# The rope's sum on VectorE instead of POOL, and four operations at other places, in a fused transformer layer on one Trainium2 core

## The chip, the core and the metric

The kernel runs on one core of a Trainium2 chip, as one launch. TensorE (PE) multiplies and writes PSUM; VectorE (DVE), ScalarE (ACT) and POOL (GpSimd) work on SBUF, the first two on PSUM as well; SyncE (SP) issues most of the transfers. Each engine has its own list of instructions and they meet in semaphores. The metric is the device time of the launch in microseconds (us); lower is better.

## What is computed

```python
# x: (8, 256, 1024) fp32, 8 samples of 256 tokens
def cond(x, ids, W, Wr, A, B):            # linear layer + gated LoRA of 8 experts, 2 chosen per token
    logits = x @ Wr.T + one_hot(ids) * 5.0
    gates  = softmax over the top 2 of logits
    return x @ W.T + 2.0 * ((x @ A.T) * gates) @ B

def attn(h, Wqkv, Wo):                    # 32 q heads, 8 k/v heads, 128 wide, causal
    q, k, v = split(h @ Wqkv.T)
    q, k = rope(q), rope(k)               # [x1*c - x2*s, x1*s + x2*c]
    return softmax(causal(q @ k.T / sqrt(128))) @ v @ Wo.T

def cond2(x, ids, W, b, As, Bs):          # linear layer + one LoRA adapter per sample
    return x @ W.T + b + 2.0 * (x @ As[ids]) @ Bs[ids]

def ffn(x, W_base, b_base, W_gate, W_thr, b_thr, A, B):   # linear layer + thresholded mixture of LoRA
    gate = softmax(x @ W_gate.T); thr = sigmoid(x @ W_thr + b_thr) / 8
    w = relu(gate - thr); w = w / sum(w)
    return x @ W_base.T + b_base + 2.0 * ((x @ A.T) * w) @ B

x = x + attn(cond(x, ...), Wqkv, Wo)
x = x + ffn(cond2(x, ...), ...)
```

## The kernel before

Every matrix product is done three times on fp32r operands: each fp32 value is split into a high part (`hi`, a cast on ScalarE) and the rest (`lo`, a subtraction on VectorE), and `product` (L693 to L695) adds hi x hi, hi x lo and lo x hi. So each tile that goes into a matmul costs ScalarE one cast and VectorE one subtraction: weights in `split_hi` and `split_lo` (`w_sb`), activations in the other `..._hi` and `..._lo`.

First, in three rounds (`form`), the second layer's weights are multiplied out; VectorE and ScalarE copy the banks out (`formed_out`, into `on_way`, L1034 and L1390), SyncE stores them (`store_formed`) and loads the next operands. Among it `form_bias` (L1373) reduces ten tiles of rows: each waits for its row's load, and SyncE's load of the next row waits for it (`row_done`).

Then the 2048 tokens go through in four chunks of 512 (two samples). A chunk is `cond`, `first_group` (q, k, v and scores of the first k/v head and its 4 q heads; the two are called `pre`), seven bodies (one for each further k/v head; the last of them with `last=True`, its scores earlier), `last_group` and `second` (`post`). A body projects q, k, v of its head in six tiles of 24 matmuls, and between their halves attends for the head before it: six blocks (`attend`), each three matmuls of `v_tok` with the probabilities `p_t` (hi, ScalarE, L1057) and `probs_low` (lo, VectorE, `moved_lo`, L1421). Then it projects with Wo and makes the scores for the next softmax. `write_o_hi` and `write_o_lo` (L1069, L1444) take a finished block of attention output out of its bank `ob`, and the fifth attend (of the block that uses that bank next) waits for the second of them.

The rope of a tile of k or q: ScalarE copies the halves crosswise out of PSUM (`rope_swap`, `swap`, L1041 and L1042); VectorE multiplies with cosine and sine (`rope_products`, L1396 into `turn`, which frees the bank, and L1398 into `swap`); POOL adds the two (`write_rope_sum`, L1323); ScalarE casts (`write_rope_hi`, L1047) and VectorE subtracts (`write_rope_lo`, L1404). There are five ropes in `first_group` and in each body, 160 in all. POOL's only other work is `normalise`, the division of the probabilities by their sum. The probabilities are transposed by VectorE in blocks of 32 (`turn_probs`, L1415) and through memory by SyncE (`move_out`, `move_in`).

What stands in which order is written by hand, engine by engine; no scheduler changes it. A wait at the head of an engine's list holds all behind it. Tiles of weights run through a ring of 5; `mm` has two banks, used in turn, and a projection waits until its bank was read (`mm_read`).

Of the kernel before, what the change touches and what calls it, by code (L numbers as in the profile page):

```python
# [27 lines left out]
ALU = mybir.AluOpType  # L28
# [5 lines left out]
KT = D // P  # L34
# [16 lines left out]
RING = 5  # L51
# [17 lines left out]
ROW_TILES = KT + 2  # L69
# [119 lines left out]
def build(nc, x_in, stream, w2_rows, u_cols, u_rows, b2, adapters_a, adapters_b, gate_w, consts, biases, ids, out):  # L189
    ctx = ExitStack()  # L190
    with ctx:
# [801 lines left out]
        def _(act):  # L993
# [139 lines left out]
            def body(sec, last=False):  # L1133

                act.wait_ge(mm_ready, sec.value("mm_ready", 0))
                split_hi(sec, 4)
                rope_swap(sec, 0, 0)
                moved_hi(sec, 0)
                split_hi(sec, 5)
                moved_hi(sec, 1)  # L1140
                write_rope_hi(sec, 0, 0)
                rope_swap(sec, 1, 1)
                moved_hi(sec, 2)
                split_hi(sec, 6)
                write_rope_hi(sec, 1, 1)
                moved_hi(sec, 3)
                write_o_hi(sec, 0)
                rope_swap(sec, 2, 2)
                moved_hi(sec, 4)
                moved_hi(sec, 5)  # L1150
                split_hi(sec, 7)
                write_rope_hi(sec, 0, 2)
                write_o_hi(sec, 1)
                rope_swap(sec, 3, 3)
                write_o_hi(sec, 2)
                split_hi(sec, 8)
                write_rope_hi(sec, 1, 3)
                rope_swap(sec, 4, 4)
                write_o_hi(sec, 3)
                write_rope_hi(sec, 0, 4)  # L1160
                split_hi(sec, 9)
                act.wait_ge(mm_ready, sec.value("mm_ready", 6))
                split_hi(sec, 10)
                if last:
                    early_scores(sec)
                    return
                act.wait_ge(mm_ready, sec.value("mm_ready", 8))
                split_hi(sec, 11)
                v_hi(sec)
                act.wait_ge(mm_ready, sec.value("mm_ready", 10))  # L1170
                split_hi(sec, 12)
                softmax_exp(sec, 0)
                softmax_exp(sec, 1)
                softmax_exp(sec, 2)
                act.wait_ge(mm_ready, sec.value("mm_ready", 12))
                split_hi(sec, 13)
                softmax_exp(sec, 3)
# [130 lines left out]
        @block.gpsimd  # L1308
        def _(pool):
            def normalise(sec):  # L1310
                for n in range(CS * QT):
                    b, qt = n // QT, n % QT
                    pool.wait_ge(rsum_ready, sec.value("rsum_ready", n + 1))
                    pool.sem_inc(passed, 1)
                    for h in range(HG):
                        pr = keys_of(n, h)
                        last = nc.gpsimd.tensor_scalar(pr, pr, rsum[:, n, h:h + 1], 1.0, ALU.mult, ALU.mult)  # L1317
                    last.then_inc(p_ready, 1)

            def write_rope_sum(sec, k):  # L1320
                s = k % 2
                pool.wait_ge(t2_ready, sec.value("t2_ready", k + 1))
                nc.gpsimd.tensor_tensor(turn[:, s, :], turn[:, s, :], swap[:, s, :], ALU.add  # L1323
                                        ).then_inc(rope_sum, 1)

            with pool.Fori(0, CHUNKS) as c:
                pre = Section("pre", c)
                for k in range(5):
                    write_rope_sum(pre, k)
                normalise(pre)  # L1330
                with pool.Fori(0, BODIES) as g:
                    sec = Section("body", c, g)
                    for k in range(5):
                        write_rope_sum(sec, k)
                    normalise(sec)


# [1 line left out]
        def _(dve):  # L1339
# [52 lines left out]
            def rope_products(sec, n, k):  # L1392
                s = n % 2

                dve.wait_ge(xs_ready, sec.value("xs_ready", k + 1))
                nc.vector.tensor_tensor(by_sample(turn[:, s, :]), by_sample(mm[:, s, :]), cos, ALU.mult  # L1396
                                        ).then_inc(mm_read, 1)
                nc.vector.tensor_tensor(by_sample(swap[:, s, :]), by_sample(swap[:, s, :]), sin, ALU.mult  # L1398
                                        ).then_inc(t2_ready, 1)

            def write_rope_lo(sec, s, k):
                dve.wait_ge(rope_hi, sec.value("rope_hi", k + 1))
# [248 lines left out]
            def body(sec, last=False):  # L1651
# [14 lines left out]
                rope_products(sec, 2, 2)  # L1666
                moved_lo(sec, 4)
                moved_lo(sec, 5)
                split_lo(sec, 7)
                write_rope_lo(sec, 0, 2)  # L1670
                write_o_lo(sec, 1)
                rope_products(sec, 3, 3)
                write_o_lo(sec, 2)
                split_lo(sec, 8)
# [41 lines left out]
            def early_scores(sec):  # L1716

                add_projection(sec, 0, 6)
                softmax_low(sec, 0, 0)
                softmax_max(sec, 0, 0)  # L1720
                split_lo(sec, 10)
                softmax_low(sec, 1, 0)
                softmax_max(sec, 1, 0)
                add_projection(sec, 1, 6)
                softmax_max(sec, 2, 0)
                softmax_max(sec, 3, 0)
                softmax_rsum(sec, 0)
                softmax_low(sec, 4, 0)
                softmax_max(sec, 4, 0)
                add_projection(sec, 2, 6)  # L1730
                softmax_rsum(sec, 1)
                turn_probs(sec, 0, 4)
                softmax_low(sec, 5, 0)
                softmax_max(sec, 5, 0)
                turn_probs(sec, 1, 4)
                softmax_max(sec, 6, 0)
                add_projection(sec, 3, 6)
                softmax_max(sec, 7, 0)
                softmax_rsum(sec, 2)
                split_lo(sec, 11)  # L1740
                add_projection(sec, 4, 6)
                softmax_rsum(sec, 3)
                turn_probs(sec, 2, 4)
                v_lo(sec, 7)
                add_projection(sec, 5, 6)
                turn_probs(sec, 3, 4)
                moved_lo(Section("post", sec.c), 0)
                add_projection(sec, 6, 6)

            def add_projection(sec, i, first_out, tokens=slice(0, CHUNK)):  # L1750
# [3 lines left out]
                                        ).then_inc(mm_read, 1)  # L1754

            def last_group(sec, before):
                moved_lo(sec, 1)
                moved_lo(sec, 2)
                write_o_lo(sec, 0)
                write_o_lo(sec, 1)  # L1760
                add_projection(before, KT - 1, 6)
# [121 lines left out]
            for m in range(3 * KT):  # L1883
# [12 lines left out]
                    write_x_lo(KT, KT - 1)  # L1896
                if m == 2 * KT + 5:
                    split_lo(Section("pre", 0), 0)
                if j == KT - 1:
                    for k in range(KT):  # L1900
                        if k % 2 or c == 2:
                            formed_out(c, k)
                    if c < 2:
                        for n in range(3):
                            write_u_lo(c + 1, n)
                if 4 <= m < 4 + RING or KT + 4 <= m < KT + 4 + ROW_TILES - RING:
                    form_bias(m - 4 if m < KT + 4 else m - KT - 4 + RING)
            for t in (2, 3):
                split_lo(Section("pre", 0), t)
            dve.wait_ge(const_loaded, 16 * N_CONST)  # L1910
# [106 lines left out]
```

## Time and profile before

| | us |
|---|---|
| median of 3 runs | 2668.34 (2667.86 to 2670.57) |
| profiled execution | 2667.07 |
| its span in the trace | 2665.3 |
| TensorE busy | 2640.9 (99%) |
| VectorE busy | 1831.4 (69%) |
| ScalarE busy | 1231.8 (46%) |
| POOL busy | 512.8 (19%), 246.6 of it in L1323 |

The granted clock of TensorE is 1.00 of full speed. Matmuls are pipelined, so a record of one overlaps the next. An engine's idle time before an instruction is put down to the semaphore that ended it. The three parts of a tile's path (ScalarE, VectorE, TensorE) are read at the same place of the timeline, in us from the span's start.

### The profile page before, as it was taken

What the parts mean: (1) busy time and instruction counts of PE and PEld (TensorE: products, weight loads), DVE (VectorE), ACT (ScalarE), POOL (GpSimd) and SP (SyncE); (2) the same over time, 40 slices, a digit from 0 to 9 for tenths busy, and PEclk for the clock granted to TensorE, in tenths of its full rate; (3) what the DMA queues carried; (4) which work ended last, traced back from release to release, by engine and by line L of the source; (5) the groups of instructions that cost most, each with busy time, mean ns of one, the idle gap of its engine ahead of it and who ended that gap; (6) DMA issues with size and microseconds to landing.
All of it is one profiled execution on the core that took longest, in us unless ns stands there. A gap on an engine that the chain in (4) does not pass through costs nothing.

```text
span 2665.3 us, 40420 instructions
## 1 busy us (share of the span) xinstructions
PE 2640.9 (99%) x12624; PEld 2218.6 (83%) x12624; DVE 1831.4 (69%) x3588; ACT 1231.8 (46%) x2489; POOL 512.8 (19%) x676
## 2 busy tenths in 40 slices
PE   8999999999999999999999999999999999999999
PEld 7988888888888888888888888888888888888887
DVE  4447777777745777777754777777774577777775
ACT  3335545555324555555423554555532455555542
POOL 0003222223002222222100322222300222222210
PEclk9999999999999999999999999999999999999999
DMA  7543444444542444444344344444454244444434
GB/s 277 182 155 131 140 153 137 135 140 132 170 153 98 151 144 144 152 137 142 114 152 147 130 141 151 137 135 140 132 167 154 94 156 143 142 147 147 139 115 143
DMA packets 238371, 386.36 MB, mean 145 GB/s; under 512 B 22576, under 2 KB 150960, under 8 KB 237744
## 3 DMA queue, kind: packets, MB, share of 16 engines
q1 hardware_dynamic: 226592, 356.44, 40.3%
q10 hardware_dynamic: 11664, 28.49, 3.1%
q8 instruction: 61, 1.00, 0.2%
q14 instruction: 54, 0.44, 0.0%
HBM read 312.41 MB, written 73.47 MB: 145 GB/s over the span
## 4 chain that ended last, share of the span: by engine, by line
PE 92%; DVE 3%; issue 2%; DMA 1%; SPq 1%; ACT 1%; POOL 1%; ACTq 0%; DVEq 0%; POOLq 0%
PE mm L693 24%; PE mm L694 24%; PE mm L695 24%; PE ob L693 3%; PE ob L695 3%; PE ob L694 3%; PE ptb L693 2%; PE ptb L694 2%; PE ptb L695 2%; PE sc L702 1%; PE sc L703 1%; SPq L594 1%; PE ob L698 1%; DVE probs_low L1421 1%; PE sc L693 1%
## 5 line engine op out<-in xcount | busy, mean ns | idle before, releaser
L693 PE MATMUL mm<-hid,w_sb 128*128 128x512 f32 (+1 forms) x1776 | 690.1, 389 | 10.2 <-DVE hid L1365 6.8
L694 PE MATMUL mm<-hid,w_sb 128*128 128x512 f32 (+1 forms) x1776 | 689.0, 388 | 0.0
L695 PE MATMUL mm<-hid,w_sb 128*128 128x512 f32 (+1 forms) x1776 | 689.0, 388 | 0.0
L1345 DVE TENSOR_TENSOR w_sb<-w_raw_sb,w_sb 128x1024 fp32r<-128x1024 f32 x395 | 531.5, 1348 | 42.5 <-ACT w_sb L997 36.2
L997 ACT CAST w_sb<-w_raw_sb 128x1024 fp32r<-128x1024 f32 x395 | 412.5, 1048 | 298.3 <-PE mm L695 261.7
L1323 POOL TENSOR_TENSOR turn<-turn,swap 128x512 f32<-128x512 f32 x160 | 246.6, 1541 | 1353.1 <-DVE swap L1398 1353.1
L693 PE MATMUL mm<-wide,w_sb 128*128 128x512 f32 (+1 forms) x1240 | 464.9, 375 | 0.6
L694 PE MATMUL mm<-wide,w_sb 128*128 128x512 f32 (+1 forms) x1240 | 463.7, 374 | 0.0
L695 PE MATMUL mm<-wide,w_sb 128*128 128x512 f32 (+1 forms) x1240 | 462.1, 373 | 0.0
L1317 POOL TENSOR_SCALAR probs<-probs,rsum 128x128 f32<-128x128 f32 (+1 forms) x512 | 266.0, 539 | 700.9 <-DVE rsum L1483 700.6
L693 PEld LDWEIGHTS mm<-hid,w_sb 128*128 128x128 f32 x1776 | 333.6, 188 | 79.5 <-DVE w_sb L1866 6.8
L695 PEld LDWEIGHTS mm<-hid,w_sb 128*128 128x128 f32 x1776 | 333.7, 188 | 68.3
L694 PEld LDWEIGHTS mm<-hid,w_sb 128*128 128x128 f32 x1776 | 333.8, 188 | 67.7
L1076 ACT ACTIVATE probs<-probs,nmax 128x128 f32<-128x128 f32 (+1 forms) x512 | 227.2, 445 | 218.6 <-DVE nmax L1478 218.1
L695 PEld LDWEIGHTS mm<-wide,w_sb 128*128 128x128 f32 x1240 | 233.6, 188 | 42.0
L693 PEld LDWEIGHTS mm<-wide,w_sb 128*128 128x128 f32 x1240 | 234.1, 189 | 40.6 <-issue 3.1
L694 PEld LDWEIGHTS mm<-wide,w_sb 128*128 128x128 f32 x1240 | 234.1, 189 | 36.0
L1396 DVE TENSOR_TENSOR turn<-mm,cst 128x512 f32<-128x512 f32 x160 | 110.2, 689 | 193.3 <-ACT swap L1042 192.4
L1753 DVE TENSOR_TENSOR acc<-mm,acc 128x512 f32<-128x512 f32 x224 | 154.3, 689 | 116.1 <-PE mm L695 114.8
L1041 ACT COPY swap<-mm 64x512 f32<-64x512 f32 x160 | 93.6, 585 | 210.8 <-PE mm L695 208.5
L1047 ACT CAST wide<-turn 128x512 fp32r<-128x512 f32 x128 | 79.7, 622 | 207.2 <-POOL turn L1323 207.2
L1421 DVE TENSOR_TENSOR probs_low<-probs,p_t 128x512 fp32r<-128x512 f32 x192 | 161.8, 856 | 6.0 <-ACT p_t L1057 5.9
(288 smaller groups left out, 3445.8 us busy)
## 6 DMA issues: line engine op xcount, KB each, us to landing
w_raw_sb<-stream SPq DMA_DIRECT2D x369, 512.0 KB, 3.7
turned_rows<-turned SPq DMA_DIRECT2D x64, 512.0 KB, 2.8
probs<-turned_rows SPq DMA_DIRECT2D x256, 128.0 KB, 3.1
w_raw_sb<-formed SPq DMA_DIRECT2D x36, 512.0 KB, 4.5
turned_rows<-turned SPq DMA_DIRECT2D x64, 256.0 KB, 2.1
probs<-turned_rows SPq DMA_DIRECT2D x256, 64.0 KB, 2.5
acc<-x ACTq DMA_DIRECT2D x4, 2048.0 KB, 8.2
v_rows<-v_raw SPq DMA_DIRECT2D x32, 256.0 KB, 2.0
```

The source lines that it names most:

```text
L693: nc.tensor.matmul(bank, w_hi_ap, x_hi_ap, start=start, stop=False, skip_group_check=True)
L694: nc.tensor.matmul(bank, w_hi_ap, x_lo_ap, start=False, stop=False, skip_group_check=True)
L695: return nc.tensor.matmul(bank, w_lo_ap, x_hi_ap, start=False, stop=stop, skip_group_check=True)
L997: nc.scalar.copy(w_sb[:, s, 0, :] if dst is None else dst, w_raw_sb[:, s, :]).then_inc(w_hi[s], 1)
L1041: nc.scalar.copy(swap[0:P // 2, s, :], mm[P // 2:P, s, :])
L1076: last = nc.scalar.activation(pr, pr, ACT.Exp, bias=nmax[:, n, h:h + 1], scale=SCALE, accum_out=rowsum[:, n, h:h + 1])
L1317: last = nc.gpsimd.tensor_scalar(pr, pr, rsum[:, n, h:h + 1], 1.0, ALU.mult, ALU.mult)
L1323: nc.gpsimd.tensor_tensor(turn[:, s, :], turn[:, s, :], swap[:, s, :], ALU.add).then_inc(rope_sum, 1)
L1345: nc.vector.tensor_tensor(lo, w_raw_sb[:, s, :], f(hi), ALU.subtract).then_inc(w_lo[s], 1)
L1396: nc.vector.tensor_tensor(by_sample(turn[:, s, :]), by_sample(mm[:, s, :]), cos, ALU.mult).then_inc(mm_read, 1)
L1421: nc.vector.tensor_tensor(probs_low[:, b, qt, kt, :], probs[:, b, qt, kt, :, :].rearrange("p h j -> p (h j)"), f(p_place(i)), ALU.subtract ...
L1753: nc.vector.tensor_tensor(acc[:, i, tokens], mm[:, n % 2, tokens], acc[:, i, tokens], ALU.add).then_inc(mm_read, 1)
```

## The change

The sum of the rope's two products moves from POOL to VectorE, right behind the products, with a wait for the second of them. In the bodies `write_o(1)` goes ahead of the cast of the second q (ScalarE) and ahead of the split of tile 7 and the low half of that q (VectorE). In the last body and `last_group` the first three `moved_lo` of the last head move: 0 ahead of the last transposes, 1 and 2 right behind them and ahead of an addition. In the forming part the reduction of row tile 8 goes ahead of the round's copies.

```diff
@@ ScalarE, body
                 split_hi(sec, 7)
+                write_o_hi(sec, 1)
                 write_rope_hi(sec, 0, 2)
-                write_o_hi(sec, 1)
                 rope_swap(sec, 3, 3)
@@ POOL
-            def write_rope_sum(sec, k):
-                s = k % 2
-                pool.wait_ge(t2_ready, sec.value("t2_ready", k + 1))
-                nc.gpsimd.tensor_tensor(turn[:, s, :], turn[:, s, :], swap[:, s, :], ALU.add
-                                        ).then_inc(rope_sum, 1)
-
             with pool.Fori(0, CHUNKS) as c:
                 pre = Section("pre", c)
-                for k in range(5):
-                    write_rope_sum(pre, k)
                 normalise(pre)
                 with pool.Fori(0, BODIES) as g:
                     sec = Section("body", c, g)
-                    for k in range(5):
-                        write_rope_sum(sec, k)
                     normalise(sec)
@@ VectorE, rope_products
                                         ).then_inc(t2_ready, 1)
+                dve.wait_ge(t2_ready, sec.value("t2_ready", k + 1))
+                nc.vector.tensor_tensor(turn[:, s, :], turn[:, s, :], swap[:, s, :], ALU.add).then_inc(rope_sum, 1)
@@ VectorE, body
                 moved_lo(sec, 5)
+                write_o_lo(sec, 1)
                 split_lo(sec, 7)
                 write_rope_lo(sec, 0, 2)
-                write_o_lo(sec, 1)
                 rope_products(sec, 3, 3)
@@ VectorE, early_scores
                 add_projection(sec, 5, 6)
+                post = Section("post", sec.c)
+                moved_lo(post, 0)
                 turn_probs(sec, 3, 4)
-                moved_lo(Section("post", sec.c), 0)
+                moved_lo(post, 1)
+                moved_lo(post, 2)
                 add_projection(sec, 6, 6)
@@ VectorE, last_group
-                moved_lo(sec, 1)
-                moved_lo(sec, 2)
                 write_o_lo(sec, 0)
@@ VectorE, forming rounds
+                if KT + 4 <= m < KT + 4 + ROW_TILES - RING:
+                    form_bias(m - KT - 4 + RING)
                 if j == KT - 1:
                     for k in range(KT):
                         if k % 2 or c == 2:
...
-                if 4 <= m < 4 + RING or KT + 4 <= m < KT + 4 + ROW_TILES - RING:
-                    form_bias(m - 4 if m < KT + 4 else m - KT - 4 + RING)
+                if 4 <= m < 4 + RING:
+                    form_bias(m - 4)
```

The built lists show it at three places. VectorE in a body, from the third rope's products to the fourth's, before (L1421 writes `probs_low`, L1345 is the split of tile 7, L1404 the low half of q, L1444 `write_o_lo`):

```order
L1396 TENSOR_TENSOR turn<-mm,cst 128x512
L1398 TENSOR_TENSOR swap<-swap,cst 128x512
L1420 REGISTER_ALU
L1421 TENSOR_TENSOR probs_low<-probs,p_t 128x512
L1420 REGISTER_ALU
L1421 TENSOR_TENSOR probs_low<-probs,p_t 128x512
L1345 TENSOR_TENSOR w_sb<-w_raw_sb,w_sb 128x1024
L1404 TENSOR_TENSOR wide<-turn,wide 128x512
L1442 REGISTER_ALU
L1444 TENSOR_TENSOR wide<-ob,wide 128x4x128
```

The same place after the change, where L1391 is the sum and L1436 `write_o_lo`:

```order
L1386 TENSOR_TENSOR turn<-mm,cst 128x512
L1388 TENSOR_TENSOR swap<-swap,cst 128x512
L1391 TENSOR_TENSOR turn<-turn,swap 128x512
L1412 REGISTER_ALU
L1413 TENSOR_TENSOR probs_low<-probs,p_t 128x512
L1412 REGISTER_ALU
L1413 TENSOR_TENSOR probs_low<-probs,p_t 128x512
L1434 REGISTER_ALU
L1436 TENSOR_TENSOR wide<-ob,wide 128x4x128
L1335 TENSOR_TENSOR w_sb<-w_raw_sb,w_sb 128x1024
L1396 TENSOR_TENSOR wide<-turn,wide 128x512
```

The sum is new in it, and `write_o_lo` has passed the split and the low half of q.

VectorE at the end of the last body, before (L1753 is an addition of a projection, L1415 the transposes):

```order
L1436 TENSOR_TENSOR v_tok<-v_raw,v_tok 128x512
L1752 REGISTER_ALU
L1753 TENSOR_TENSOR acc<-mm,acc 128x512
L1415 STREAM_TRANSPOSE turned<-probs 128x4x4x32 x2
L1420 REGISTER_ALU
L1421 TENSOR_TENSOR probs_low<-probs,p_t 128x512
L1752 REGISTER_ALU
L1753 TENSOR_TENSOR acc<-mm,acc 128x512
L1420 REGISTER_ALU
L1421 TENSOR_TENSOR probs_low<-probs,p_t 128x512
L1420 REGISTER_ALU
L1421 TENSOR_TENSOR probs_low<-probs,p_t 128x512
```

The same place after the change, where L1748 is the addition and L1407 the transposes:

```order
L1428 TENSOR_TENSOR v_tok<-v_raw,v_tok 128x512
L1747 REGISTER_ALU
L1748 TENSOR_TENSOR acc<-mm,acc 128x512
L1412 REGISTER_ALU
L1413 TENSOR_TENSOR probs_low<-probs,p_t 128x512
L1407 STREAM_TRANSPOSE turned<-probs 128x4x4x32 x2
L1412 REGISTER_ALU
L1413 TENSOR_TENSOR probs_low<-probs,p_t 128x512
L1412 REGISTER_ALU
L1413 TENSOR_TENSOR probs_low<-probs,p_t 128x512
L1747 REGISTER_ALU
L1748 TENSOR_TENSOR acc<-mm,acc 128x512
```

The first `probs_low` has passed the transposes, the other two the second addition.

VectorE at the end of the second forming round, before (two reductions stand as two rows each):

```order
L1373 ISA probs,formed_bias<-probs 128x1024
L1373 ISA formed_bias 128x1
L1390 COPY on_way_59<-ob 128x384
L1390 COPY on_way_61<-ptb 128x384
L1390 COPY on_way_63<-sc 128x384
L1390 COPY on_way_57<-mm 128x384
L1365 TENSOR_TENSOR hid<-acc,hid 128x272 x3
L1373 ISA probs,formed_bias<-probs 128x1024
L1373 ISA formed_bias 128x1
```

The same place after the change, where L1363 is the reduction and L1380 the copies:

```order
L1363 ISA probs,formed_bias<-probs 128x1024
L1363 ISA formed_bias 128x1
L1363 ISA probs,formed_bias<-probs 128x1024
L1363 ISA formed_bias 128x1
L1380 COPY on_way_59<-ob 128x384
L1380 COPY on_way_61<-ptb 128x384
L1380 COPY on_way_63<-sc 128x384
L1380 COPY on_way_57<-mm 128x384
```

The second reduction has passed four copies and three splits.

## Rows read from the trace of the kernel before

**Rows 1.** The page, part 1: busy us (share of the span) xinstructions, each engine.
```profile
PE 2640.9 (99%) x12624; PEld 2218.6 (83%) x12624; DVE 1831.4 (69%) x3588; ACT 1231.8 (46%) x2489; POOL 512.8 (19%) x676
```
**Rows 2.** TensorE's waits: who waited for whom: us in total, times, longest us.
```profile
PE ob L693 <- DVE wide L1444: 5.3, 4, 1.4
...
PE ob L693 <- DVE probs_low L1421: 2.0, 8, 0.3
```
**Rows 3.** Timeline, end of forming (start us, us, engine, ...), and issues (KB, us to landing).
```profile
87.82 0.33 SPq L516 DMA_DIRECT2D probs<-u_rows  x1
...
95.40 1.22 DVE L1373 CUSTOM_DVE_ANT_0 probs<-probs 128x1024 f32<-128x1024 f32 x1
...
98.46 3.71 SPq L547 DMA_DIRECT2D formed<-on_way  x6
...
102.01 0.48 ACT L1034 COPY on_way<-mm 128x384 f32<-128x384 f32 x1 [7.00 <-DMA formed<-on_way]
...
102.55 0.39 PE L693 MATMUL mm<-hid,w_sb 128*128 128x272 f32 x1 [2.76 <-ACT on_way L1034]
...
w_raw_sb<-stream SPq DMA_DIRECT2D x369, 512.0 KB, 3.7
```
**Rows 4.** Timeline, first body of the first chunk: VectorE, ScalarE, TensorE.
```profile
243.09 2.32 DVE L1345 TENSOR_TENSOR w_sb<-w_raw_sb,w_sb 128x1024 fp32r<-128x1024 f32 x1
...
248.42 2.38 DVE L1421 TENSOR_TENSOR probs_low<-probs,p_t 128x512 fp32r<-128x512 f32 x2
250.73 1.21 DVE L1345 TENSOR_TENSOR w_sb<-w_raw_sb,w_sb 128x1024 fp32r<-128x1024 f32 x1
...
252.47 0.68 DVE L1444 TENSOR_TENSOR wide<-ob,wide 128x512 fp32r<-128x512 f32 x1
...
250.29 0.62 ACT L1047 CAST wide<-turn 128x512 fp32r<-128x512 f32 x1 [0.98 <-POOL turn L1323]
...
253.20 0.50 PE L693 MATMUL ob<-p_t,v_tok 128*128 128x512 f32 x1 [1.33 <-DVE wide L1444]
```
**Rows 5.** Timeline, first chunk's last seam: VectorE, ScalarE, TensorE.
```profile
666.86 1.31 DVE L1415 STREAM_TRANSPOSE turned<-probs 128x512 f32<-128x512 f32 x2 [0.38 <-POOL probs L1317]
...
669.26 1.28 DVE L1421 TENSOR_TENSOR probs_low<-probs,p_t 128x512 fp32r<-128x512 f32 x2
...
667.86 1.14 ACT L1057 CAST p_t<-probs 128x512 fp32r<-128x512 f32 x2 [1.79 <-DMA probs<-turned_rows]
...
668.87 0.49 PE L693 MATMUL ob<-p_t,v_tok 128*128 128x512 f32 x1 [0.34 <-DVE probs_low L1421]
...
669.99 0.50 PE L693 MATMUL ob<-p_t,v_tok 128*128 128x512 f32 x1 [0.17 <-DVE probs_low L1421]
```
**Rows 6.** Groups of VectorE (xcount | busy us, mean ns | idle before), and its timeline in the gates.
```profile
L1398 DVE TENSOR_TENSOR swap<-swap,cst 128x512 f32<-128x512 f32 x160 | 108.8, 680 | 0.0
...
140.50 0.42 DVE L1547 TENSOR_TENSOR probs<-probs 128x256 f32<-128x256 f32 x1
140.95 0.43 DVE L1548 TENSOR_TENSOR probs<-probs 128x256 f32<-128x256 f32 x1
```
**Rows 7.** Timeline, scores of the first chunk's `pre`: VectorE, TensorE.
```profile
219.35 0.69 DVE L1404 TENSOR_TENSOR wide<-turn,wide 128x512 fp32r<-128x512 f32 x1
...
220.19 0.37 PE L702 MATMUL sc<-k_t,wide 128*128 128x256 f32 x1
```
**Rows 8.** Timeline, first attend of the first body: VectorE, TensorE.
```profile
236.28 0.79 DVE L1421 TENSOR_TENSOR probs_low<-probs,p_t 128x512 fp32r<-128x512 f32 x1
...
237.54 0.39 PE L695 MATMUL mm<-hid,w_sb 128*128 128x512 f32 x1
237.77 0.39 PE L693 MATMUL ob<-p_t,v_tok 128*128 128x512 f32 x1
```
**Rows 9.** Timeline, a regular body: VectorE's second rope, TensorE's weight load behind it.
```profile
301.94 0.68 DVE L1396 TENSOR_TENSOR turn<-mm,cst 128x512 f32<-128x512 f32 x1
...
303.54 0.19 PEld L693 LDWEIGHTS mm<-hid,w_sb 128*128 128x128 f32 x1
```

## The prediction

> **What bounds the kernel now.** I began with the busy times: TensorE is busy for 99% of the span [rows 1]. A change on the other engines can win only TensorE's idle time, so the waits of TensorE's matmuls came next [rows 2]. Two kinds return in every chunk: four waits for `wide` of L1444 (5.3 us, the longest 1.4) and eight for `probs_low` (2.0 us). A third stands alone in the part that forms the second layer's weights, 2.76 us behind `on_way` of L1034 [rows 3]. Then I took the timeline of each place, to see which engine or transfer holds the last link. They follow place by place.
>
> A stall costs more than its idle time. Matmuls of 512 columns last 0.39 us in the record, but start every 0.23 us [rows 8], so 0.16 us is overlap that a stall loses. The first one after a stall lasts 0.50 [rows 4], since its successor comes 0.1 us late. I charge idle time + 0.26: 5.3 + 4 x 0.26 = 6.4 us for the four, 2.0 + 8 x 0.26 = 4.1 us for the eight, 2.76 + 0.26 = 3.0 us for the one.
>
> **Part 1, `form_bias` ahead of the copies at the end of a forming round.** The reduction of row tile 8 runs at 95.40, behind four copies and three splits of VectorE. Only its end lets SyncE's list go on: the load of row tile 9, three loads of `acc`, then the stores of `formed`, the first issued at 98.46. The copy at 102.01 on ScalarE waited 7.00 us for that store to land, and TensorE waited for that copy until 102.55 [rows 3]. After the change the reduction starts when its row has landed. The load was issued at 87.82, and 512 KB take a median 3.7 us [rows 3], so at about 91.5, which is 3.9 us earlier. SyncE's loads and stores come forward with it, the copy's start to about 98.1, its end to 98.6. TensorE, without the 2.9 us lost before that matmul, gets there at 99.6, so the whole 3.0 us goes, with 1 us to spare. The price: four copies on VectorE start only at 92.7. TensorE returns to the first of those banks after another 24 matmuls on `lora_b`, and ScalarE's casts there do not wait for VectorE, so I cost it at nothing; without that cover it would be a stall of some 2 us. Ends: 0 (another transfer takes the place) and 3.0. I take **-3.0**.
>
> **Part 2, the sum of the rope on VectorE.** 160 additions leave POOL and come to VectorE. Nearest row: the product into `swap`, 128x512 in SBUF too, 0.68 us; two instructions of that size take 1.28 in a row [rows 5, 6], so an overlap of 0.08. The sum waits for the product just ahead on its own engine. The same form of wait is in the gates: L1548 starts at 140.95, where L1547 of 0.42 us ended at 140.92 [rows 6]. So a sum starts 0.03 after the product's end and pushes what stands behind it on VectorE by 0.03 + 0.08 + 0.60 = 0.71 us. It is done 0.71 after the product. On POOL it takes longer.
>
> The Trainium skill (VectorE: DVE Perf Modes, section "The DRAIN you can't avoid") says that chaining VectorE operations with a semaphore after each costs nothing extra. The row shows a small cost instead, 0.03 us and the lost overlap. By the page the push would be 0.60, and the forecast some 0.5 us lower.
>
> Against the push stands what POOL takes from VectorE today: two operations of `probs_low` take 2.38 us while POOL adds, where two take 1.28 elsewhere, and a split takes 2.32 where another takes 1.21 [rows 4, 5]. So 1.1 us goes back each time.
>
> Does the push reach TensorE? The places where VectorE has the least lead:
> *Regular bodies* (24 of the 28 that follow `pre`). The second rope's first product starts at 301.94 and ends at 302.62; it frees the bank whose next weights load at 303.54 [rows 9]. One sum stands ahead: 303.33, still 0.2 us in time even without any relief at the port. Cost 0, the narrowest lead I found in these bodies.
> *First body of each chunk.* The first attend needs the `probs_low` that starts at 236.28 and lasts 0.79; its matmul stands at 237.77, its weights 0.23 earlier at 237.54 [rows 8]. One sum ahead: 236.99, and 0.68 long again, so it ends at 237.67, 0.13 after the weights were due. That is a late weight load without a late matmul, 0.1 us in each of four chunks: **+0.4**, bounds 0 and 1.2 (matmul late by 0.2 too).
> *Scores at the end of `pre`.* The low half of the last q starts at 219.35 after 0.11 us of waiting for ScalarE, and is done at 220.04; the scores' matmul at 220.19 comes right behind [rows 7]. The fifth rope's sum stands ahead of it: 0.71 - 0.11 = 0.60 later, less up to 0.1, because ScalarE's chain, which waited for POOL, runs ahead. The end goes to 220.6 and the matmul to 220.7. New stall of 0.5 us in each chunk: **+2.0**, bounds 0.35 and 0.8 each (1.4 to 3.2). All behind it moves along.
>
> **Part 3, `write_o(1)` ahead of the split of tile 7 (VectorE) and of the cast of q (ScalarE).** This is the wait before 253.20 [rows 4]. Today VectorE goes from two `probs_low` (248.42) through the split at 250.73 and one low half of q to L1444 at 252.47. ScalarE's half of it stands behind a cast of q at 250.29, which waited 0.98 us for POOL. After: ScalarE can do it at 249.3 to 249.9. On VectorE the third rope comes 0.4 earlier (1.1 of port relief in the split at 243.09, one sum of 0.71 added). Then 248.42 - 0.4 + 0.71 for the sum, and 1.2 for two `probs_low`: L1444 starts at 249.9 and is done at 250.6. TensorE would load the attend's weights at 253.20 - 1.50 - 0.23 = 251.5. The stall goes, with 0.9 us to spare; next in line is the low half of q, which only the scores need. **-6.4**, or 0 if the order did not matter.
>
> **Part 4, `moved_lo` at the last seam.** Before: two transposes at 666.86, after 0.38 us of waiting for POOL, then `probs_low` 0, an addition, and `probs_low` 1 and 2 at 669.26. TensorE waited 0.34 and 0.17 us [rows 5], lost 1.04 us. After: tile 0 fills the wait ahead of the transposes and pushes them by some 0.2 us; it is done at about 667.1, where TensorE wants it at 668.87 - 0.50 = 668.4. Tile 1 then waits for ScalarE's cast, the first of the two at 667.86, done at 668.5 (its transfer sets that) [rows 5], and its low half at 669.2. TensorE wants it at 669.05: about 0.2 late, plus 0.1. Tile 2 ends at 669.8, as its weights load. So 0.3 of 1.04 remains: -0.7 a chunk, **-2.8** (bounds -1.6 and -3.6). The addition goes behind both, to 669.7; its bank is wanted only after half a projection (12 matmuls of 0.23 us) that follows the third attend. Nothing.
>
> **Sum**: -3.0 + 0.4 + 2.0 - 6.4 - 2.8 = -9.8 us. The profiled execution took 2667.1 us (span 2665.3), so 2657.3 for such a one; the median of the runs is 1.3 above it, so 2668.3 - 9.8 = **2658.5 us**.
>
> **Rivals.**
> (a) *The forming seam keeps its stall*, because another transfer or the row's own landing takes the place of the store. For: it hangs on landings, which vary. Against: 1 us to spare. 2658.5 + 3.0 = 2661.5.
> (b) *The first body's stall only moves*: the chain from the third attend over ScalarE and VectorE back to the fifth stays as late, because two sums (1.4 us) lie on it. For: the chain is VectorE's work without a gap from 243.09 on. Against: 2 x 1.1 us of port relief and 1.7 us of split and low half taken off it. 2658.5 + 6.4 = 2664.9.
> (c) *Slower*: the sum costs VectorE not 0.71 but what its operations take when they are held up, about 1.8 (2.38 for two, where one takes 0.6), so a push of 1.8 or more. In a regular body the second rope's product would end at 302.62 + 1.8 = 304.4 against weights due at 303.54 and a matmul at 303.77: 24 x (0.65 + 0.1) = 18 us, and 4 x 1.1 more at `pre` and at the first attend each (9 us). 2658.5 + 27 = 2685. It decides from a push of 0.9 us on, and outweighs all gains from about 1.3. Against: once the sums have gone, POOL does nothing beside the ropes.
> (d) *It does not do what it says*: VectorE and ScalarE have no stall to give, and the pushes cancel the rest, within 3 us of before. Against: the releasers are named, and each has an instruction of the diff ahead of it.
>
> **How the numbers follow.** Forecast 0.67, its own range 2656 to 2661.5 (the bounds of the costs at `pre`, at the first attend and at the last seam). (a) 0.13, (b) 0.12, (c) 0.05, (d) 0.03. A measurement of this kernel can tell 0.2%, 5.3 us, from no change. Faster by more, below 2663.0: the forecast and (a), 0.80. Within: (b) and (d), 0.15. Slower: (c), 0.05. The range 2655.0 to 2664.0 takes in the forecast with its bounds and (a), and leaves out (b), (c) and (d), 0.20.
>
> **What would show it.** The third forming round's first matmul without idle time, near 99.6. No wait of `ob` for `wide` in the first bodies. One short wait for `probs_low` a chunk at the last seam, not two. A new wait of TensorE before the scores of `pre`, four times about 0.5 us. Splits and `probs_low` beside the ropes back at 1.2 and 0.68 us. Wrong would be idle time of TensorE in regular bodies, or a late attend at the head of the first body that costs over 0.3 us.

## The result and the profile after

The changed kernel takes 2658.44 us, median of 6 runs (2657.41 to 2659.39); the kernel before, beside it, 2669.78 (2667.86 to 2671.42). The ratio is 0.9961, 95% interval 0.9950 to 0.9971: faster by 11.3 us in the medians, and by 10.0 in the spans of the two profiled executions (2665.3 and 2655.3). Predicted were 2658.5 us, and -9.8.

The page after, part 1, answers to [rows 1]:

```profile
PE 2638.8 (99%) x12624; PEld 2218.7 (84%) x12624; DVE 1853.2 (70%) x3748; ACT 1231.8 (46%) x2489; POOL 266.2 (10%) x516
```

VectorE has 160 instructions more but only 21.8 us more work. Its groups after (columns as in [rows 6]) say why:

```profile
L1335 DVE TENSOR_TENSOR w_sb<-w_raw_sb,w_sb 128x1024 fp32r<-128x1024 f32 x395 | 480.8, 1220 | 42.7 <-ACT w_sb L997 36.3 <-DVE v_raw L1420 6.1 <-DVE formed_bias L1913 0.2
...
L1413 DVE TENSOR_TENSOR probs_low<-probs,p_t 128x512 fp32r<-128x512 f32 x192 | 128.3, 682 | 7.0 <-ACT p_t L1057 7.0
...
L1391 DVE TENSOR_TENSOR turn<-turn,swap 128x512 f32<-128x512 f32 x160 | 110.8, 693 | 5.5
```

The sums cost 110.8 us, 0.69 each. The same groups of before:

```profile
L1345 DVE TENSOR_TENSOR w_sb<-w_raw_sb,w_sb 128x1024 fp32r<-128x1024 f32 x395 | 531.5, 1348 | 42.5 <-ACT w_sb L997 36.2 <-DVE v_raw L1428 6.1 <-DVE formed_bias L1918 0.2
L1421 DVE TENSOR_TENSOR probs_low<-probs,p_t 128x512 fp32r<-128x512 f32 x192 | 161.8, 856 | 6.0 <-ACT p_t L1057 5.9
```

Splits and `probs_low` gave back 50.7 and 33.5 us, since nothing adds on POOL beside them any more: with the sum alone moved (first experiment below) their means are 1220 and 678 ns, with the moves alone and POOL still adding they stay at 1348 and 860 ns.

TensorE's waits after (columns of [rows 2]):

```profile
PE mm L693 <- DVE hid L1355: 7.4, 1, 7.4
PE sc L693 <- issue: 1.3, 1, 1.3
PE sc L702 <- DVE wide L1396: 0.8, 4, 0.2
PE ob L693 <- DVE probs_low L1413: 0.6, 3, 0.2
PE mm L693 <- ACT on_way L1034: 0.5, 1, 0.5
PE mm L693 <- DVE acc L1791: 0.3, 1, 0.3
```

The 5.3 us behind `wide` and the 2.76 behind `on_way` are gone, `probs_low` fell from 2.0 to 0.6, and a wait of 0.2 us stands before the scores of each `pre`. Both traces record the same 12624 matmuls, so their starts can be compared one by one. Where the difference of the starts jumps, a place has gained or lost time:

| place | us |
|---|---|
| forming round | -3.03 |
| scores of `pre` (0.36 + 3 x 0.37) | +1.48 |
| first attend (+0.77), and two waits of the next projection for `turn` that vanish (-0.54) | +0.23 |
| fifth attend (4 x 1.52 to 1.62) | -6.37 |
| last seam (0.53, 0.60, 0.61, 0.81) | -2.56 |
| one wait for `acc`, second chunk | +0.54 |
| turns of the chunks (a wait of 1.3 new, +1.28; one of 1.4 gone, -1.36) | -0.08 |
| the rest | -0.20 |
| sum | -9.99 |

The two waits at the turns come and go from trace to trace (last section); that they nearly cancel in this pair is chance.

The places in the trace after. Forming, SyncE, VectorE, ScalarE and TensorE, answering to [rows 3]:

```profile
92.71 0.33 SPq L516 DMA_DIRECT2D probs<-u_rows  x1
...
94.52 4.51 SPq L547 DMA_DIRECT2D formed<-on_way  x7
```

```profile
91.45 1.23 DVE L1363 CUSTOM_DVE_ANT_0 probs<-probs 128x1024 f32<-128x1024 f32 x1 [3.35 <-DMA probs<-u_rows]
```

```profile
98.23 0.48 ACT L1034 COPY on_way<-mm 128x384 f32<-128x384 f32 x1 [3.27 <-DMA formed<-on_way]
```

```profile
99.58 0.29 PE L693 MATMUL mm<-hid,w_sb 128*128 128x272 f32 x1
```

The reduction starts as its row lands, the store is issued at 94.52 instead of 98.46, and the copy is done 0.9 us before TensorE comes.

Scores of `pre`, VectorE and TensorE, answering to [rows 7]:

```profile
212.46 0.68 DVE L1388 TENSOR_TENSOR swap<-swap,cst 128x512 f32<-128x512 f32 x1
213.17 0.69 DVE L1391 TENSOR_TENSOR turn<-turn,swap 128x512 f32<-128x512 f32 x1
213.78 1.22 DVE L1335 TENSOR_TENSOR w_sb<-w_raw_sb,w_sb 128x1024 fp32r<-128x1024 f32 x1
...
216.64 0.69 DVE L1396 TENSOR_TENSOR wide<-turn,wide 128x512 fp32r<-128x512 f32 x1
```

```profile
217.46 0.38 PE L702 MATMUL sc<-k_t,wide 128*128 128x256 f32 x1 [0.20 <-DVE wide L1396]
```

The sum starts 0.03 us after the product's end, and the split behind it at 213.78 instead of 0.60 after 212.46: the push is 0.72 us. By the Trainium skill's page (VectorE: DVE Perf Modes, section "The DRAIN you can't avoid"), which lets a chain with a semaphore after each operation cost nothing extra, it would be 0.60; the measurement decides for 0.72.

First body, VectorE and TensorE, answering to [rows 4]:

```profile
241.02 1.22 DVE L1335 TENSOR_TENSOR w_sb<-w_raw_sb,w_sb 128x1024 fp32r<-128x1024 f32 x1
...
245.88 1.29 DVE L1413 TENSOR_TENSOR probs_low<-probs,p_t 128x512 fp32r<-128x512 f32 x2
247.09 0.69 DVE L1436 TENSOR_TENSOR wide<-ob,wide 128x512 fp32r<-128x512 f32 x1
```

```profile
248.92 0.39 PE L693 MATMUL ob<-p_t,v_tok 128*128 128x512 f32 x1
```

The split that took 2.32 us takes 1.22, two `probs_low` take 1.29, and the fifth attend at 248.92 has its bank 1.1 us early.

Last seam of the first chunk, VectorE and TensorE, answering to [rows 5]:

```profile
661.93 0.82 DVE L1413 TENSOR_TENSOR probs_low<-probs,p_t 128x512 fp32r<-128x512 f32 x1
...
664.30 1.29 DVE L1413 TENSOR_TENSOR probs_low<-probs,p_t 128x512 fp32r<-128x512 f32 x2 [0.33 <-ACT p_t L1057]
```

```profile
665.05 0.50 PE L693 MATMUL ob<-p_t,v_tok 128*128 128x512 f32 x1 [0.24 <-DVE probs_low L1413]
```

Tile 0 is done 1.2 us before its attend at 663.96, tile 1 waits for ScalarE's cast, and one short wait is left.

### The profile page after: what moved, and what is told of

The parts are those of the page before. It is cut to its first block, busy times and chain, and to the rows that moved or that the text cites. A ratio compares the mean times of both kernels' runs of the same rounds, so it can differ in the third digit from the quotient of the medians.

```text
span 2655.3 us, 40260 instructions
## 1 busy us (share of the span) xinstructions
PE 2638.8 (99%) x12624; PEld 2218.7 (84%) x12624; DVE 1853.2 (70%) x3748; ACT 1231.8 (46%) x2489; POOL 266.2 (10%) x516
## 4 chain that ended last, share of the span: by engine, by line
PE 96%; DVE 1%; DMA 1%; issue 1%; ACT 0%; SPq 0%; DVEq 0%; POOL 0%; ACTq 0%; POOLq 0%
PE mm L693 25%; PE mm L694 25%; PE mm L695 25%; PE ob L693 3%; PE ob L694 3%; PE ob L695 3%; PE ptb L694 2%; PE ptb L695 2%; PE ptb L693 2%; PE sc L702 1%; PE sc L703 1%; PE ob L698 1%; PE sc L693 1%; PE sc L695 1%; PE sc L694 1%
## 5 line engine op out<-in xcount | busy, mean ns | idle before, releaser
L1335 DVE TENSOR_TENSOR w_sb<-w_raw_sb,w_sb 128x1024 fp32r<-128x1024 f32 x395 | 480.8, 1220 | 42.7 <-ACT w_sb L997 36.3
L1748 DVE TENSOR_TENSOR acc<-mm,acc 128x512 f32<-128x512 f32 x224 | 154.3, 689 | 116.1 <-PE mm L695 114.8
L1057 ACT CAST p_t<-probs 128x512 fp32r<-128x512 f32 x192 | 115.6, 620 | 76.4 <-DMA probs<-turned_rows 74.5
L1413 DVE TENSOR_TENSOR probs_low<-probs,p_t 128x512 fp32r<-128x512 f32 x192 | 128.3, 682 | 7.0 <-ACT p_t L1057 7.0
L1407 DVE STREAM_TRANSPOSE turned<-probs 128x512 f32<-128x512 f32 x192 | 127.3, 688 | 4.4 <-POOL probs L1317 4.2
```

Of the source, the lines that this page charges most:

```text
L1057: nc.scalar.copy(p_place(i), probs[:, b, qt, kt, :, :].rearrange("p h j -> p (h j)")).then_inc(ptb_hi, 1)
L1335: nc.vector.tensor_tensor(lo, w_raw_sb[:, s, :], f(hi), ALU.subtract).then_inc(w_lo[s], 1)
L1407: last = nc.vector.transpose(dst, probs[:, b, qt, kt, :, :].rearrange("p h (b i) -> p h b i", b=4))
L1413: nc.vector.tensor_tensor(probs_low[:, b, qt, kt, :], probs[:, b, qt, kt, :, :].rearrange("p h j -> p (h j)"), f(p_place(i)), ALU.subtract ...
L1748: nc.vector.tensor_tensor(acc[:, i, tokens], mm[:, n % 2, tokens], acc[:, i, tokens], ALU.add).then_inc(mm_read, 1)
```

## The experiments

The runs were taken in three groups, each with the kernel before on the same chip: median 2667.81 (19 runs), 2667.78 (15) and 2667.89 us (9). Beside the changed kernel, in the result, the kernel before had 2669.78, 2 us more. So a median is set against the kernel before of its own group; the changed kernel stands at -11.3 by that measure in the result and at -11.0 in the third group.

**The sum alone**, without the four moves:

```diff
+                dve.wait_ge(t2_ready, sec.value("t2_ready", k + 1))
+                nc.vector.tensor_tensor(turn[:, s, :], turn[:, s, :], swap[:, s, :], ALU.add).then_inc(rope_sum, 1)
-                    write_rope_sum(sec, k)
```

> Before, with the rope's sum on VectorE and none of the four moves. Theory (order): the four waits in the first bodies are mostly a matter of order. With the sum on VectorE but write_o behind the split and the low half of q, VectorE reaches write_o at 247.3 + 0.7 (sum) + 1.2 (two probs_low) + 1.7 (split, low half) = 251.6 in the clock of before instead of 252.5, so a stall of about 0.6 + 0.1 us stays in each first body; with the new stall of 0.37 us before the scores and 0.06 at the first attend that is -0.5 us a chunk: 2 us faster than before (0.5 to 3.5). Forming stall and last seam as before. Rival (port): freeing VectorE of POOL's additions removes the first bodies' stalls by itself: about 4.5 to 5 us faster than before, no wait of ob for write_o left.

2665.04 us (11 runs), ratio 0.9988 (0.9979 to 0.9997): -2.8. Against before, the scores cost 4 x 0.37, the fifth attend gives back 1.01, 1.02, 1.08 and 0.82. Its waits keep a third of a microsecond each there on average:

```profile
PE ob L693 <- DVE probs_low L1413: 2.1, 8, 0.4
PE ob L693 <- DVE wide L1436: 1.4, 4, 0.5
PE sc L702 <- DVE wide L1396: 0.8, 4, 0.2
```

So the move of the sum, its own time on VectorE counted in, takes 3.9 of the 6.4 us of that stall; the rest is a matter of order.

**The moves alone**, the sum left on POOL, in the same group:

```diff
+                write_o_lo(sec, 1)
                 split_lo(sec, 7)
                 write_rope_lo(sec, 0, 2)
-                write_o_lo(sec, 1)
...
+                moved_lo(post, 0)
                 turn_probs(sec, 3, 4)
+                moved_lo(post, 1)
+                moved_lo(post, 2)
...
+                if KT + 4 <= m < KT + 4 + ROW_TILES - RING:
+                    form_bias(m - KT - 4 + RING)
```

> Before, with the four moves alone; the sum stays on POOL. Theory (order): write_o_lo would start at 248.4 + 2.3 = 250.7 in the clock of before and end at 251.4, and the attend's weights are due at 251.5: the first bodies' stall goes with no lead, 0 to 0.2 us left each. Forming -3.0, last seam -2.5, first bodies -6.2, and no new stall before the scores or at the first attend: 11.5 us faster than before, so about 1.5 us faster than the whole change. Rival (port): without the relief the first bodies keep their stall: 5.5 us faster than before, 4 to 5 slower than the whole change.

2656.89 us (5 runs), ratio 0.9957 (0.9943 to 0.9971): -10.9. The stall of the fifth attend is gone completely, with POOL still adding, and no wait stands before the scores. The moves carry the whole gain. The two parts overlap at the fifth attend: -2.8 and -10.9 do not add up to -11.3.

**Without the move of `form_bias`:**

```diff
-                if KT + 4 <= m < KT + 4 + ROW_TILES - RING:
-                    form_bias(m - KT - 4 + RING)
-                if 4 <= m < 4 + RING:
-                    form_bias(m - 4)
+                if 4 <= m < 4 + RING or KT + 4 <= m < KT + 4 + ROW_TILES - RING:
+                    form_bias(m - 4 if m < KT + 4 else m - KT - 4 + RING)
```

> The whole change without the move of form_bias. Theory: TensorE waits again about 2.8 us for on_way at the head of the third forming round, and all behind it is as in the whole change: 3.0 us slower than the whole change, 7.0 to 8 us faster than before. Rival (something behind the seam takes the wait up): the same time as the whole change within 1 us.

2661.53 us (9 runs), ratio 0.9972 (0.9962 to 0.9982): -6.3 against before, so the move is worth some 4.7 to 5.1 us, with what the clock loses behind the stall (below); the bare medians of the two groups, 2661.53 and 2658.44, differ by 3.1. The stall is back, 3.15 + 0.10 us at one matmul. The trace shows something more behind it (timeline of TensorE, then its busy time and granted clock by stretch):

```profile
102.49 0.39 PE L693 MATMUL mm<-hid,w_sb 128*128 128x272 f32 x1 [2.99 <-ACT on_way L1034]
...
103.59 0.29 PE L695 MATMUL ob<-hid,w_sb 128*128 128x272 f32 x1
103.72 0.35 PE L693 MATMUL ptb<-hid,w_sb 128*128 128x272 f32 x1
103.87 0.43 PE L694 MATMUL ptb<-hid,w_sb 128*128 128x272 f32 x1
104.09 0.43 PE L695 MATMUL ptb<-hid,w_sb 128*128 128x272 f32 x1
```

```profile
102.50:104.00 1.50, 1.50 (x11) 1.50 (x12) 1.21 (x2) 1.09 (x2) 0.00 (x0) 0.93 1.14 337
104.00:107.20 3.20, 3.20 (x16) 3.20 (x15) 2.47 (x5) 1.06 (x3) 0.00 (x0) 0.50 1.10 325
107.20:110.00 2.80, 2.80 (x24) 2.80 (x23) 1.22 (x2) 1.37 (x2) 0.00 (x0) 1.00 0.89 324
```

1.3 us after the end of a stall of 3.0 us the granted clock falls to 0.50, the 1.2 GHz level, until 107.2: 15 matmuls start every 0.227 us instead of every 0.125, another 1.5 us. Not each execution has it. Counted over the runs of the three groups, the mean granted clock was below 1.00 in 39 of 63 runs of the three kernels that keep this stall (before, the sum alone, this one), and in 1 of 51 of those that have lost it (the wide pad below, which has stalls of its own, left out).

**Without the move of `write_o(1)`:**

```diff
                 split_lo(sec, 7)
                 write_rope_lo(sec, 0, 2)
+                write_o_lo(sec, 1)
```

> The whole change without the moves of write_o on VectorE and ScalarE. Theory (order): a stall of about 0.6 + 0.1 us returns in each first body: 2.5 us slower than the whole change (1.5 to 3.5), 7.5 faster than before. Rival (port): same time as the whole change, the relief alone removed the stall.

2659.11 us (5 runs), ratio 0.9965 (0.9952 to 0.9979). That is -8.7 against before, 2.3 to 2.6 less than the changed kernel has; the bare medians, 2659.11 and 2658.44, differ by 0.7 only, but come from different groups. Matmul by matmul the fifth attends are later by 0.79, 0.58, 0.63 and 0.54, in sum 2.5 us, and the wait of the sum-alone kernel is there again:

```profile
PE ob L693 <- DVE wide L1436: 1.4, 4, 0.5
```

So with the sum on VectorE this move is worth 2.5 us; without it, 6.4.

**Without the move of `moved_lo`:**

```diff
-                post = Section("post", sec.c)
-                moved_lo(post, 0)
                 turn_probs(sec, 3, 4)
-                moved_lo(post, 1)
-                moved_lo(post, 2)
+                moved_lo(Section("post", sec.c), 0)
```

> The whole change without the moves of the three moved_lo at the last seam. Theory: each last seam loses 1.04 us again instead of 0.4 on the average: 2.5 us slower than the whole change (1.5 to 3.5), eight waits of ob on probs_low back. Rival (the wait only moves to the write_o chain behind it, which sets the seam's end): the same time as the whole change within 1 us.

2658.75 us (5 runs), ratio 0.9964 (0.9950 to 0.9977). That is -9.0 against before, 1.9 to 2.3 less than the changed kernel has. At the last seam the matmuls are later by 0.45, 0.53, 0.54 and 0.74, 2.3 us in sum, as eight waits instead of three:

```profile
PE ob L693 <- DVE probs_low L1413: 1.7, 8, 0.3
```

**A wider push.** After each sum VectorE reduces 600 columns into a tile whose content nothing uses, 0.77 us:

```diff
+                dve.wait_ge(padded, sec.value("padded", k))
+                nc.vector.reduce_max(gw_raw[:, 0:1], cst[:, 0:PAD], AX).then_inc(padded, 1)
```

> The whole change with one idle instruction more behind each sum on VectorE (a maximum over 600 columns of constants, about 0.70 us, its result unused), so the push of a rope is 1.4 us instead of 0.72. Theory (each place has its own lead): regular bodies have 0.34 us of lead between the second rope's product and the weights behind it, so each comes late by 0.2 + 0.1 us, 24 x 0.3 = 7; the scores of pre 0.7 later, 2.8; the first attend 0.6 later, 2.4; the fifth attend of the first bodies near its end of lead, 0 to 2: 12 to 14 us slower than the whole change. Rival (VectorE is busy for 70% and simply has the room): 160 x 0.7 = 112 us more work hide but for the scores: 3 us slower.

2665.33 us (11 runs), ratio 0.9991 (0.9982 to 1.0000), span 7.4 us above the changed kernel's, where 12 to 14 were expected. It lands at scores (4 x 0.68), first attends (4 x 0.67), the Wo projections of the first bodies (4 x 0.41) and seams. The pad adds 0.69 us to the push (it starts at 302.17, the next operation at 302.86), and scores and first attends pass it on in full. The 24 regular bodies lose nothing, although the prediction had them stall from a push of 0.9 us on, and it is 0.72 + 0.69 = 1.41 here. The timeline at the place of [rows 9], VectorE and TensorE:

```profile
300.25 0.68 DVE L1390 TENSOR_TENSOR turn<-mm,cst 128x512 f32<-128x512 f32 x1
```

```profile
300.58 0.39 PE L699 MATMUL ob<-p_t,v_tok 128*128 128x512 f32 x1
300.81 0.39 PE L697 MATMUL mm<-hid,w_sb 128*128 128x512 f32 x1
```

The matmul behind the attend starts at 300.81, while the product is still reading its bank until 300.93, and does not wait. It writes the other bank. It belongs to the second half of the tile that was begun before the attend; the freed bank is wanted with the next tile, after 12 matmuls and one more attend.

**A push wider still.** The reduction doubled, of 750 columns each:

```diff
-PAD = 600
+PAD = 750
...
+                nc.vector.reduce_max(gw_raw[:, 0:1], cst[:, 0:PAD], AX)
+                nc.vector.reduce_max(gw_raw[:, 1:2], cst[:, 0:PAD], AX).then_inc(padded, 1)
```

> After each rope's sum VectorE reduces 750 columns twice into an unused tile, about 0.92 us each by the 0.77 us that 600 columns took, so a push of 0.71 + 1.85 = 2.6 us a rope. Theory of the prediction (in a regular body the second rope's product frees the bank whose weights load 0.92 us later): the product ends 2.6 us later than before, against 1.15 us to the matmul, so idle time of 1.5 us in each of 24 regular bodies, 36 us, and some 20 us at the chunk heads and seams: about 2714. Rival (the bank is wanted a whole tile later, 4.3 us after the product; the attends of a regular body have leads of 2.8 us and more): no idle time in regular bodies, 7 us before the scores, 7 us at the first attends, some 5 us at the seams: about 2678.

2781.37 us (4 runs), ratio 1.0421 (1.0405 to 1.0437). Both theories missed: 2714 and 2678 were expected. The waits of TensorE:

```profile
PE mm L697 <- DVE wide L1443: 60.0, 28, 2.2
PE sc L706 <- DVE wide L1403: 7.6, 4, 1.9
```

No matmul waits for `turn`: the bank is free in time even at a push of 2.4 us (0.72, and 1.68 from 330.55 to 332.23 below). What is late in each of 28 bodies is the last `write_o_lo`, which the projection with Wo needs. VectorE and TensorE there:

```profile
329.94 0.69 DVE L1395 TENSOR_TENSOR turn<-turn,swap 128x512 f32<-128x512 f32 x1
330.55 0.93 DVE L1397 TENSOR_REDUCE gw_raw<-cst 128x1 f32<-128x750 f32 x1
331.39 0.92 DVE L1398 TENSOR_REDUCE gw_raw<-cst 128x1 f32<-128x750 f32 x1
332.23 0.68 DVE L1443 TENSOR_TENSOR wide<-ob,wide 128x512 fp32r<-128x512 f32 x1
```

```profile
333.04 0.49 PE L697 MATMUL mm<-wide,w_sb 128*128 128x512 f32 x1 [2.14 <-DVE wide L1443]
```

```profile
333.80:338.00 4.20, 4.20 (x13) 3.26 (x12) 1.88 (x3) 0.00 (x0) 0.00 (x0) 0.59 0.26 90
```

In the changed kernel the same `write_o_lo` is done 1.9 us before its weights load, with the smaller pad 1.2. That is one pad less, since VectorE still waits for ScalarE between two ropes, and what a pad pushed before such a wait is forgotten. With the wide pad the waits between the ropes are gone: from 300.6, at the body's first rope, to 333.4 VectorE has no gap over 0.04 us. The waits it has in the changed kernel over that stretch (0.19, 0.88 and 2.45 us) take up 3.5 of the 8.4 us of five pads, and most of what is left turns a lead of 1.9 us into 2.1 us of idle time. The clock falls behind 21 of these 28 stalls (0.59 in the stretch above); the 153 matmuls of the Wo projections that each start 0.2 us later after the one ahead of them are 30 of the 125 us by which the span exceeds that of the changed kernel.

**Three more operations moved** on top of the change: the low half of the last q ahead of the first softmax, the first `probs_low` of a body ahead of its transposes, one more `form_bias` ahead of the splits.

```diff
+                write_rope_lo(sec, 0, 4)
                 softmax_low(sec, 0, 2, FIRST_ORDER)
...
-                turn_probs(sec, 3)
                 moved_lo(sec, 0)
+                turn_probs(sec, 3)
...
+                    if m == KT - 1:
+                        form_bias(m - 4)
```

> The whole change and three moves more on VectorE: the low half of the last q ahead of the first scores' softmax in pre; the first probs_low of a body ahead of the last two transposes; the reduction of row tile 3 ahead of the three splits (not the copies) at the end of the first forming round. Theory: before the scores 0.37 us a chunk less (1.5), at the first attend 0.2 less in two chunks and little in the others, where the next wait takes it up (0.3), forming 0.8: 2.6 us faster than the whole change (1.5 to 3.5). Rival (the softmax of the first scores, now 0.6 later, holds the matmuls behind): no gain before the scores, 1 us faster.

2655.81 us (5 runs), ratio 0.9951 (0.9938 to 0.9966). All eight new losses are gone. With the third of these operations, but the sum on POOL:

> Before with the four moves, the sum on POOL, and the reduction of row tile 3 ahead of the three splits at the end of the first forming round. Theory: 0.8 us less than with the four moves alone, so about 11.7 us faster than before and 2.3 faster than the whole change, level with the kernel of the three further moves. Rival (the row of tile 3 lands too late for the earlier place): splits wait, TensorE stalls about 1 us at the second round's head: equal to the four moves alone or slower.

2656.77 us (5 runs), ratio 0.9953 (0.9939 to 0.9966), -11.0 against before, where the moves alone have -10.9, so that `form_bias` brings nothing that shows.

**The three side by side**, on one chip in one group, five runs each.

> The changed kernel once more, as the reference for the two beside it. Both theories: 2658.4 us, as before (2657.4 to 2659.4), and a granted clock of 1.00 in every run.

> The four moves, the sum left on POOL. Theory A (on top of the moves the sum on VectorE only costs): 1.5 us under the changed kernel, its new idle time before the scores of `pre` (4 x 0.37) and at the first attend (4 x 0.06) being absent: about 2656.9. Rival B (the 1.5 us between two separate calls was the chip's scatter): within 0.5 us of the changed kernel.

> The changed kernel with three more operations at other places (write_rope_lo(4) ahead of the first softmax in `pre`, moved_lo(0) ahead of the last transposes at a body's head, form_bias(3) ahead of the splits of its round). Theory A (the push of the sum can be hidden by order alone): 2.6 us under the changed kernel, 2655.8, and the lowest of the four kernels here. Rival B: equal to the kernel with the sum on POOL, 2656.9, the rest scatter.

| kernel | us | ratio to before |
|---|---|---|
| changed | 2656.93 (2654.70 to 2657.89) | 0.9956 (0.9942 to 0.9969) |
| moves alone, sum on POOL | 2654.66 (2653.91 to 2656.11) | 0.9950 (0.9936 to 0.9963) |
| sum on VectorE, three more moves | 2653.66 (2653.39 to 2654.63) | 0.9947 (0.9933 to 0.9960) |

Moves alone against the changed kernel, matmul by matmul: scores -0.36, -0.38, -0.38, -0.38, first attends -0.21, -0.19, -0.19, -0.19, in sum -2.3, the same as between the medians. Between the first traces of the two kernels the same eight places differ by 2.25 us, though the medians of their groups did not show it (-10.9 and -11.3 against before); waits for `turn` in the next projection, which vary from trace to trace, gave 1.3 of it back there. On top of the moves the sum on VectorE only costs at these places. With the further moves the cost is hidden, and that kernel has the lowest median of all here; its 1.0 us under the moves alone lies inside the overlap of their ranges, and remains open.

## Why the prediction was right, and where it was not

**Part 1, -3.0: right**, in size and in steps: reduction expected at 91.5 and found at 91.45, copy at 98.1 and 98.23, matmul at 99.6 and 99.58. Rival (a) falls. It left out the clock behind the stall, worth up to 1.5 us in some executions of before.

**Part 2, push of 0.71: right**, 0.72. Rival (c), a sum that is held up, falls with it: the mean is 0.69 us. The **scores** were put too high, +2.0 for +1.48: 0.50 each where 0.37 was measured. The **first attend** was put too low at 0.1 each: it is late by 0.10 and its successor by 0.10 more, 0.19 to 0.21 each, because late weights did make a late matmul. Two waits of the next projection, which I had not priced, vanish in this pair of traces (0.27 each), so +0.4 stood against +0.23. Against the moves alone, where nothing else differs, the two terms are +2.3 for +2.4.

**The regular bodies: right number, wrong step.** The cost is 0 as forecast, but "it frees the bank whose next weights load at 303.54" is false. I took the nearest `mm` weight load behind the attend for the next user of that bank, though a tile is 24 matmuls and an attend stands in its middle. By the two pads the bank is wanted later, and what bounds these bodies is the last `write_o_lo`. Rival (c)'s decision point of 0.9 us was wrong with it: at a push of 1.41 none of them waits and the kernel is still 2.5 us under before, at 2.4 all of them wait, and for something else.

**Part 3, -6.4: right** in the sum (-6.37). L1436 starts at 247.09; with the 2.7 us by which TensorE is ahead of its old time there (3.03 - 0.36 - 0.21 + 0.27), that is 249.8 against 249.9 predicted. Rival (b) falls. What the prediction did not see is that the gain has two causes that overlap: moving the sum alone brings 3.9 us, the order alone all of it, and after either the other has less left to give.

**Part 4, -2.8: right** within 0.24 (-2.56), from its own experiment 2.3. The wait of tile 1 for ScalarE's cast was foreseen at 0.2 us, and is 0.24, 0.18 and 0.16 in three chunks, none in the fourth.

The sum was -9.8; the traces give -9.99, and that it is so near owes something to luck: scores and first attend came out 0.7 us below their terms, the last seam, the wait for `acc` and the rest 0.5 above. The median is luck in part as well: 2658.44 stands beside a kernel before of 2669.78, where the forecast had started from 2668.3, and the same kernel gave 2656.93 in the third group. Nothing here supports rival (d).

## What to carry to other kernels

Before taking a lead from a timeline, find the instruction that really needs the buffer: count the uses of the ring, since the nearest load of the same name may go to the other bank. A lead is then spent once per push only while the engine still has waits to absorb the earlier ones; without them all pushes of the stretch add up, and one more step turns no loss into 4%. And when a change has several parts, measure the parts alone: here the engine swap, the largest edit, is worth 2.8 us by itself and costs 2.3 on top of the reordering that goes with it.

## What the runs showed of the hardware that I had not expected

- TensorE's granted clock fell to 0.50 for 3.4 us (103.8 to 107.2) beginning some 1.3 us after a stall of 3.0 us, in some executions and not in others. In the wide-pad kernel, whose 28 stalls last 2.1 us, it fell behind 21 of them in the profiled run and averaged 0.987 to 0.988 over every run. In the profiled run of before it did not fall, neither behind the stalls of 1.3 us nor behind the one of 2.76.
- At a chunk's turn TensorE sometimes waits 1.2 to 1.6 us for nothing that the profile shows. In the trace after, between the second and the third chunk:

```profile
1388.29 0.49 PE L693 MATMUL sc<-p_t,w_sb 128*128 128x512 f32 x1 [1.31 <-issue]
```

  It comes none to two times in an execution, at different chunks, in 8 of the 14 traces of this study. In some the profile puts it down to `wide` (in before at 2027.62, 1.39 us), but that is not what ends it: the matmul does not read `wide`, and at another turn of the same trace it starts at 1393.04, before that operation (1393.71). The wait is as large as a term of the sum, which is why single parts were read matmul by matmul too and not from medians alone. Its cause was not tried.
